# The small group of a chunk, taken last instead of second by VectorE, ScalarE and the reads

## The edit

The order of the groups becomes 0, 1, 2, s on VectorE, on ScalarE and in the reads. TensorE's loop stays as it was, except that chunk 0, whose R factors come from transposes on TensorE and not from DRAM, gets those transposes in the new order too. The number of instructions and their sizes stay.

```diff
@@ -48,7 +48,7 @@
 RSQ = 1.0 / math.sqrt(1.0 + 1e-5)
 
 
-POS = {0: 0, "s": 1, 1: 2, 2: 3}
+POS = {0: 0, 1: 1, 2: 2, "s": 3}
 
 OUTS = [(1, m) for m in range(K1)] + [(2, m) for m in range(K2)] + [(3, m) for m in range(K3)]
 NOUT = len(OUTS)
@@ -316,7 +316,7 @@
                 sp.wait_ge(x_out, 16 * n)
                 for v in range(2):
                     sp.dma_start(s[:, v, :], rows_from(x, RPT * v, 0)).then_inc(s_in[n % 2], 16)
-                for g in (0, "s", 1, 2):
+                for g in (0, 1, 2, "s"):
                     if n >= 2:
                         sp.wait_ge(mul_done, 4 * n - 4 + POS[g] + 1)
                     if g == "s":
@@ -455,17 +455,17 @@
             pe.wait_ge(bt_lo, 2)
             pe.wait_ge(first_hi, 1)
             high_products(0, 0)
-            pe.wait_ge(ef_dve, 3)
-            direct(S3, psO[0])
+            pe.wait_ge(ef_act, 2)
+            direct(R1, psO[0])
             pe.wait_ge(first_lo, 1)
             low_products(0, 0)
-            pe.wait_ge(ef_act, 2)
-            direct(R1, psO[1])
+            pe.wait_ge(ef_act, 3)
+            direct(R2, psO[1])
             pe.wait_ge(qh_done, 1)
             high_products(0, 1)
-            pe.wait_ge(ef_act, 3)
+            pe.wait_ge(ef_dve, 3)
             pe.wait_ge(mul_done, 1)
-            direct(R2, psB[1])
+            direct(S3, psB[1])
             pe.wait_ge(ql_done, 1)
             low_products(0, 1)
 
@@ -612,10 +612,10 @@
             copy(QHb[0][:, 1, :], Qb[0][:, 1, :]).then_inc(qh_done, 1)
             act.wait_ge(wrap_done, 1)
             copy(turned(R2), fields(5 * RPT, 1)).then_inc(ef_act, 1)
+            round_high(0, 0, 1)
+            round_high(0, 0, 2)
+            spread_x(0, 2 * DG, 2 * DG)
             round_high(0, 0, "s")
-            round_high(0, 0, 1)
-            spread_x(0, 2 * DG, 2 * DG)
-            round_high(0, 0, 2)
             spread_dnn(0)
             round_high(1, 1, 0)
             act.wait_ge(aff, 3)
@@ -631,7 +631,7 @@
             for n in range(NC):
                 for k in range(KT):
                     if n + 1 < NC and n != JOIN and k in (1, 2, 4):
-                        round_high(n + 1, n + 1, {1: "s", 2: 1, 4: 2}[k])
+                        round_high(n + 1, n + 1, {1: 1, 2: 2, 4: "s"}[k])
                     if (n, k) in SPREAD:
                         spread_x(SPREAD[n, k], 0, DG)
                         spread_dnn(SPREAD[n, k])
@@ -642,14 +642,14 @@
                         copy_sum(n)
                     for kind, *which in JOBS[n, k]:
                         if n == JOIN and kind == "out" and which[1:] in ([1, 3], [1, 4]):
-                            round_high(n + 1, n + 1, 0 if which[2] == 3 else "s")
+                            round_high(n + 1, n + 1, 0 if which[2] == 3 else 1)
                         run[kind](*which)
                         for layer, m0, mt in PIECES:
                             if kind == "out" and which[1:] == [layer, m0 + mt - 1]:
                                 high_activations(which[0], layer, m0, mt)
                 if n == JOIN:
-                    round_high(n + 1, n + 1, 1)
                     round_high(n + 1, n + 1, 2)
+                    round_high(n + 1, n + 1, "s")
                 else:
                     copy_sum(n)
                 if n + 2 < NC and n + 1 != JOIN:
@@ -828,14 +828,14 @@
             tt(Qb[0][:, 1, :], psB[1][0:KR, :], S[0][:, 1, :], ALU.mult).then_inc(mul_done, 1)
             dve.wait_ge(first_hi, 1)
             tt(QLb[0][:, 0, :], Qb[0][:, 0, :], QHb[0][:, 0, :].bitcast(fp32), ALU.subtract).then_inc(first_lo, 1)
-            first_multiply("s", psO[0], 4)
+            first_multiply(1, psO[0], 4)
             dve.wait_ge(qh_done, 1)
             tt(QLb[0][:, 1, :], Qb[0][:, 1, :], QHb[0][:, 1, :].bitcast(fp32), ALU.subtract).then_inc(ql_done, 1)
-            first_multiply(1, psO[1], 5)
+            first_multiply(2, psO[1], 5)
+            subtract(0, 0, 1)
+            first_multiply("s", psB[1], 6)
+            subtract(0, 0, 2)
             subtract(0, 0, "s")
-            first_multiply(2, psB[1], 6)
-            subtract(0, 0, 1)
-            subtract(0, 0, 2)
             linear_sum(0)
             multiply(1, 1, 0)
 
@@ -869,26 +869,26 @@
                     multiply(n + 1, n + 1, 0)
                 if n + 1 < NC:
                     subtract(n + 1, n + 1, 0)
-                    multiply(n + 1, n + 1, "s")
+                    multiply(n + 1, n + 1, 1)
                 between(n, KT - 1 if n == JOIN else 0)
                 if n + 1 < NC:
-                    multiply(n + 1, n + 1, 1)
+                    multiply(n + 1, n + 1, 2)
                 if n != JOIN:
                     between(n, 1)
                 if n + 1 < NC:
-                    subtract(n + 1, n + 1, "s")
+                    subtract(n + 1, n + 1, 1)
                 if n != JOIN:
                     between(n, 2)
                 if n + 1 < NC:
-                    multiply(n + 1, n + 1, 2)
+                    multiply(n + 1, n + 1, "s")
                 if n != JOIN:
                     between(n, 3)
                 if n + 1 < NC:
-                    subtract(n + 1, n + 1, 1)
+                    subtract(n + 1, n + 1, 2)
                 if n != JOIN:
                     between(n, 4)
                 if n + 1 < NC:
-                    subtract(n + 1, n + 1, 2)
+                    subtract(n + 1, n + 1, "s")
                 if n != JOIN:
                     between(n, 5)
                 if n + 2 < NC and n + 1 != JOIN:
```

## The program it belongs to

```python
linear_logits = dense_x @ dense_W + dense_b + lin_emb[fld, discrete_x].sum(axis=1)
x_embeds = emb_W[fld, discrete_x]
h = concatenate([x_embeds.reshape(B, -1), dense_x], axis=1)
h = relu(bn(h @ W1 + b1))        # 1024; then 512 and 256 wide
...
x0 = concatenate([x_embeds, dense_x[:, :, None] * dense_proj], axis=1)
xj = x0
for W in (cin_W0, cin_W1, cin_W2):
    cin_out = einsum('bcd,bnd,fcn->bfd', xj, x0, W)
    p_list.append(cin_out.sum(axis=-1))
    xj = cin_out
return linear_logits + dnn_logits + concatenate(p_list, 1) @ cin_out_W + cin_out_b
```

## The kernel as it stood

| what | value |
|---|---|
| measured time, median of 3 | 508.12 us |
| the profiled execution's own time | 506.42 us |
| its span in the trace | 504.6 us |
| TensorE matmul busy | 469.7 us (93%) |
| VectorE busy | 362.8 us (72%) |
| ScalarE busy | 245.6 us (49%) |
| mean granted TensorE clock | 0.978 |

### Profiler output for the unedited kernel

One profiled execution on the slowest core, in us unless ns is written; L12 is line 12 of the kernel. 1 busy time (PEld: TensorE's weight loads), 2 busy tenths in 40 slices (PEclk: granted clock), 3 DMA queues, 4 the chain that ended last, 5 costly groups with the idle time before them and its releaser, 6 DMA issues.

```text
span 504.6 us, 6670 instructions
## 1 busy us (share of the span) xinstructions
PE 469.7 (93%) x2503; PEld 403.2 (80%) x2503; DVE 362.8 (72%) x431; ACT 245.6 (49%) x361; POOL 252.6 (50%) x213
## 2 busy tenths in 40 slices
PE   2997967968989999999999999999999999999996
PEld 2975845767778888888788888888888888888986
DVE  5358845869777787779686898696775978767651
ACT  1277513845564457444644465544735465444320
POOL 6777877878878886878067834884000000000000
PEclk9999979899989999999999999999999999999997
DMA  8982344054563444544344443534343344324000
GB/s 309 323 268 56 91 115 127 5 141 113 140 170 97 115 126 130 125 125 119 116 123 112 107 141 107 143 96 128 90 133 108 96 122 122 108 79 141 23 0 2
DMA packets 37079, 60.41 MB, mean 120 GB/s; under 512 B 7058, under 2 KB 10770, under 8 KB 37047
## 3 DMA queue, kind: packets, MB, share of 16 engines
q1 hardware_dynamic: 30391, 58.16, 36.2%
q0 software_dynamic: 6656, 1.82, 6.0%
HBM read 55.00 MB, written 4.96 MB: 119 GB/s over the span
## 4 chain that ended last, share of the span: by engine, by line
PE 75%; DMA 7%; DVE 6%; ACT 5%; issue 4%; SPq 2%; DVEq 0%; ACTq 0%
PE psA L413 8%; PE psA L414 8%; PE psB L421 8%; PE psB L416 8%; PE psA L420 8%; PE psB L415 8%; PE psO L440 6%; PE psO L443 6%; PE psO L442 6%; DMA R<-XD 3%; DVE Qb L765 3%; PE psX L391 2%; DMA XD<-X 2%; PE psA L367 2%; ACT QHb L581 2%
## 5 line engine op out<-in xcount | busy, mean ns | idle before, releaser
L345 POOL DMA_INDIRECT E<-in_table,idx x208 | 252.3, 1213 | 94.7 <-issue 62.1
L765 DVE TENSOR_TENSOR Qb<-R,S 117x1024 f32<-117x1024 f32 x93 | 113.3, 1218 | 37.7 <-PE psB L421 20.8
L581 ACT CAST QHb<-Qb 117x1024 fp32r<-117x1024 f32 x95 | 99.9, 1051 | 77.2 <-DVE Qb L765 75.9
L771 DVE TENSOR_TENSOR QLb<-Qb,QHb 117x1024 fp32r<-117x1024 f32 x95 | 115.7, 1225 | 23.5 <-ACT QHb L581 23.2
L413 PE MATMUL psA<-QHb,AH 117*128 117x512 f32 x192 | 77.5, 404 | 11.3 <-ACT QHb L581 10.0
L420 PE MATMUL psA<-QLb,AH 117*128 117x512 f32 x192 | 76.1, 396 | 0.0
L414 PE MATMUL psA<-QHb,AL 117*128 117x512 f32 x192 | 76.0, 396 | 0.0
L416 PE MATMUL psB<-QHb,BL 117*128 117x512 f32 x192 | 75.8, 395 | 0.0
L415 PE MATMUL psB<-QHb,BH 117*128 117x512 f32 x192 | 75.8, 395 | 0.0
L421 PE MATMUL psB<-QLb,BH 117*128 117x512 f32 x192 | 75.6, 394 | 0.0
L587 ACT ACTIVATE A<-psO,shift,scale 128x256 f32<-128x256 f32 x56 | 31.4, 563 | 63.1 <-PE psO L443 63.0
(11 more groups left out here) (141 smaller groups left out, 759.9 us busy)
## 6 DMA issues: line engine op xcount, KB each, us to landing
R<-XD SPq DMA_DIRECT2D x93, 234.0 KB
S<-XD SPq DMA_DIRECT2D x62, 234.0 KB
XD<-X SPq DMA_DIRECT2D x31, 156.0 KB
R<-XD SPq DMA_DIRECT2D x62, 78.0 KB
E<-in_table,idx POOLq DMA_INDIRECT x208
w1raw<-in_w1c SPq DMA_DIRECT2D x3, 832.0 KB, 11.6
d1raw<-in_W SPq DMA_DIRECT2D x1, 2048.0 KB, 21.7
d2raw<-in_W SPq DMA_DIRECT2D x1, 2048.0 KB, 27.6
```

The costliest lines, as they stand in the source:

```text
L345: pool.indirect_dma_start(E[p][:, ND + f, :], None, table, bass.IndirectOffsetOnAxis(ap=idx[:, t, f:f + 1], axis=0), element_offset=f * V ...
L581: copy(grouped(c, g, QHb, QHs)[:, :, :], grouped(c, g, Qb, Qs)[:, :, :]).then_inc(qh_done, 1)
L765: tt(grouped(c, g, Qb, Qs)[:, :, :], R[u][:, :].rearrange("p (a x) -> p a x", a=1).broadcast_to([KR, w, CW]), S[c % 2][:, 0:w, :], ALU.mul ...
L771: tt(grouped(c, g, QLb, QLs)[:, :, :], grouped(c, g, Qb, Qs)[:, :, :], grouped(c, g, QHb, QHs)[:, :, :].bitcast(fp32), ALU.subtract).then_ ...
```

## On the chip

Change in run time: +0.76%.

The changed kernel took 511.27 us, the median of 12 runs (509.6 to 515.51), beside 507.91 us of the kernel before (12 runs, 504.69 to 509.42): ratio 1.0076, 95% interval 1.0051 to 1.01, so 3.4 us slower. The profiled execution took 510.9 us with a span of 509.0 us, against 506.42 and 504.6 before.

A forecast was written before the change was run, and what follows sets the result against it. TensorE was taken as the bound over most of the run, starving before its last long stop at 141 us. Terms gave +2.3 us there and 0.5 at a later stop: 510.9 us, range 508.6 to 513.2.

The forecast's parts named there:

- X of chunk 2: ScalarE's queue: this copy stands behind all roundings of its chunk, so the last is now small; about +0.1 us.
- X of chunk 3: ScalarE's queue: this copy stands behind two roundings, which now means two full multiplies; +0.53 us.
- the weight casts up to X of chunk 4: ScalarE's queue: chunk 3's roundings ahead of the weight casts; +0.15 us.
- X of chunk 6: ScalarE's queue: this copy stands right behind one rounding, now a full multiply and a full rounding; 0.53 + 0.43 = +0.96 us.
- EX and the transposes behind it: ScalarE's queue at 140 us: EX stands behind two roundings, +0.53 us; TensorE's transposes of the next x wait for it.
- A short stop of the same kind at about 250 us: A later, short stop of TensorE, like the one at 141 us, was to grow by another 0.5 us.
- There I count nothing: Full part: VectorE idles for TensorE at group 2, but everything is a chunk ahead, so no cost was charged.
- The added idle time: Full part: VectorE now idles for TensorE at group 2 with the small group not yet done; nothing charged.
- The strongest rival: Waits for group 1, part of 10.0 us behind QHb, lie on the path; 141 us stop shrinks; about 506.9 us; no chance given.

## Afterwards

### Why the prediction was right

**The time.** Forecast were 510.9 us (508.6 to 513.2), that is 2.8 us more than before, and a slowdown of over 0.5% as the likeliest outcome, at 54%; measured were 511.27 us beside 507.91, 3.4 us more, and a ratio of 1.0076. The mechanism was right; the sum was short by 0.6 us, nearly all of it in one step (below).

**The main cause.** The changed kernel is slower because ScalarE's queue has the copies X and EX at fixed places behind a fixed number of roundings, and with the small group last the roundings (and multiplies) ahead of them are full ones, while TensorE starves in the first 145 us. Up to the last long stop there, this made the stretches of the chain from a chunk's first multiply to the copy X or EX behind it 2.39 us longer in sum. With the new order and only X of chunks 3 and 6 and the first EX copy of tile 2 moved one rounding forward, the kernel took 504.41 us, 0.995 of the kernel before, where the change alone took 1.0076. With the new order from chunk 7 on alone it took 507.84 us, a ratio of 1.0011, and up to chunk 6 alone 1.0025 and 1.0051 in two measurements. So the place of these copies in the queue sets the time. The moved copies save more than the change had cost, so this run by itself does not measure the change; the stretches above and the two parts do. The Trainium skill, "PSUM — Partial Sum Buffer", section "Engine vs sequencer instructions", has it that "ScalarE/VectorE/GpSimdE queues are strict FIFO"; by that rule a copy whose input is ready must wait for the rounding ahead of it, and the trace agrees: ScalarE idled 2.00 us ahead of such a rounding and only then did X.

**The terms.** The prediction worked out, per place, how much later X or EX would come. Forecast and measured (start times subtracted in both traces): X of chunk 2, 0.1 and 0.24 us; X of chunk 3, 0.53 and 0.53; the weight casts up to X of chunk 4, 0.15 and 0.15; X of chunk 6, 0.96 and 0.95; EX and the transposes behind it, 0.53 and 0.52. The sum was 2.3 forecast and 2.39 measured, and in three later traces with the new order in the early chunks it came out within 0.02 us of that; in a fourth, with the reads put back in the old order, it was 2.59. A short stop of the same kind at about 250 us was to grow by 0.5, and grew from 0.63 to 1.16.

**"There I count nothing."** For the part where TensorE is full the prediction charged nothing beyond the stop at about 250 us, since everything there is a chunk ahead. That step missed 0.56 us. The dense network works on pairs of row tiles; the first product of the last pair waits for its inputs A0H and A0L, and this stop grew from 0.42 to 0.98 us, also with the new order in the late chunks alone. In the changed kernel ScalarE did the EX copies ahead of it, and the activation behind them, 5.02 us later than before (414.14 for 409.12), where the stop at about 250 us had moved 3.95 us (253.39 for 249.44); VectorE made up half of the difference, since it then had one small subtraction in place of a full one. It is another place of the same kind: the EX copies stand behind two full roundings there, where one had been small. The early places (2.39), 0.53 and 0.56 give 3.5 us, beside 3.4 measured in the medians.

**The added idle time.** That VectorE would now idle for TensorE at group 2 was right and larger than the words suggest: 41.7 us for 20.8. It cost little, because it mostly took the place of other waits of VectorE. With the new order from chunk 7 on alone this wait was 41.7 us too, but VectorE's idle time in all rose only from 141.8 to 142.9 us, as much as the two late stops of TensorE grew (1.1 us).

**The strongest rival.** It said that the earlier group 1 would shorten waits on the path and give 506.9 us. The waits did go (five for QHb, 10.0 us, became two, 9.1 us), but what was gained there was lost again at the later stops: TensorE's wait for X of chunk 6 grew from 1.27 to 2.12 us, and the last long stop, behind EX, came at 144.28 us of the trace and not at 141.06.

**The reads.** The prediction left as they were the four stretches of the chain from a copy X through the write and the reads to the next first multiply. Their sum was 34.55 us before and 34.36 with the new order from chunk 7 on alone. It was 36.03 and 34.94 in two traces of the changed kernel, 35.50 with only the reads put back in the old order, 36.36 and 38.15 with the new order up to chunk 6 alone, and 37.08 with the three copies moved forward. Two traces of one kernel thus differ by 1.09, but all six with the new order in the early chunks are longer than both with the old one, by 0.4 us at the least, so it is not shown that the growth is scatter alone. It is not the order of the reads that makes the loss: with only the reads put back the kernel still took 510.24 us (1.0069). In the medians little is left for the reads, since the 3.5 us above stand beside 3.4 us measured, and 3.3 in a second measurement of the same kernel. How much of the reads' growth belongs to the change is open. Also open is why both traces with the new order up to chunk 6 alone had the longest reads of chunk 6 (9.79 and 10.77 us, against 8.61 and 8.78 with the whole change); each was taken in the slowest of its twelve executions.

### What to carry to other kernels

When work of unequal size is reordered in a queue, look at what else stands in that queue at fixed places: a copy that opens the next chunk's reads inherits the size of whatever now stands ahead of it, and in the part where the main engine starves each such place is paid. Put such a copy ahead of the work that it does not need; here three such moves took some 6 us off the changed kernel, where the two orders of the groups differ by 3.4 us. Judge such a change by the stretches of the chain inside the queues, most of which repeated to some hundredths of a microsecond where the whole time scattered by several, and not by busy time or by the total of one kind of wait.

### What the runs showed of the hardware

The way from the copy X of chunk 4 through the write and the reads to the first multiply took 9.13 and 10.06 us in two traces of the same kernel, the changed one. Over all eight traces it lay between 9.11 and 10.38 us, while the whole times of twelve executions of one kernel lay 4.7 us apart before and 5.9 us after.

After a longer idle time TensorE stayed longer at the lower level of its clock. With the new order in the chunks up to 6 alone it had idled 5.33 us ahead of the transposes at 145.17 us, and the granted clock was half, that is the 1.2 GHz level, all through the 5 us from 145 on. In the changed kernel it had idled 2.59 us ahead of the transposes at 144.28 us, and the mean granted clock of the same 5 us was 0.66. The stretches of the first, then of the changed kernel (us; busy us of PE, PEld, DVE, ACT, POOL; granted clock, DMA share, GB/s):

```profile
145.00:150.00 5.00, 4.83 (x23) 4.76 (x24) 3.13 (x5) 3.61 (x8) 3.80 (x4) 0.50 0.51 125
150.00:155.00 5.00, 5.00 (x25) 4.31 (x25) 1.88 (x4) 2.10 (x3) 3.78 (x4) 0.92 0.36 103
```

```profile
145.00:150.00 5.00, 5.00 (x28) 4.86 (x27) 2.36 (x4) 3.34 (x5) 3.78 (x5) 0.66 0.53 140
150.00:155.00 5.00, 5.00 (x23) 4.12 (x23) 3.63 (x4) 1.53 (x2) 3.85 (x4) 1.00 0.56 149
```

From these transposes to the next ones took 18.29 us after 5.33 us of idle time, and 18.26 us after 6.35 in a second trace of that kernel. In the six other traces, with 2.59 to 4.33 us of idle time, it took 17.19 to 17.34 us. The cost did not grow evenly with the idle time: 4.33 us of it were followed by 17.30 us and 2.59 us by 17.32, while 5.33 us cost 1.0 us more.
